# A router and attention front ahead of an expert stage: the stage's first product is issued one body earlier, in other PSUM banks

## The chip, the cores and the metric

The kernel runs on one core of one Trainium2 chip. The metric is the device time of one execution in microseconds (us). Of the kernel before, three runs were timed and their median is given. One further execution was profiled; its trace is what this document reads.

## What is computed

Eight sequences of 256 bytes go through one layer of a small language model (2048 tokens, width 128). The reference, cut to what matters here:

```python
def reference(x, ...):
    h = tok(x)                       # byte embedding and six hashed n-gram embeddings, then a projection
    h = h + attn(layernorm(h))       # per sequence: q, k, v; weights 1 + s + s*s/2 of the scores, causal; Wo
    h = h + ffn(layernorm(h))
    return h

def ffn(x):                          # 8 experts, each takes its 1024 best of all 2048 tokens
    probs = softmax(x @ Wr, axis=0)  # over the tokens
    vals, idx = top_k(probs.T, 1024)
    for e in range(8):
        hid = gelu(x[idx[e]] @ W1[e] + b1[e])      # 128 -> 512
        out[idx[e]] += vals[e] * (hid @ W2[e] + b2[e])
```

The kernel computes each expert's output for all 2048 tokens and multiplies by a weight per token, which is zero for tokens that the expert doesn't take. The choice of tokens is a search on VectorE that goes on beside the expert products.

## The kernel before

Every engine has its own instruction queue, written out by hand; the engines meet through semaphores only. What stands in a queue is done in that order, so an instruction that waits holds up all that is behind it on its engine.

**The front** is a loop of eight bodies, one for each sequence (`BATCH` = 8), on TensorE (PE), ScalarE (ACT) and VectorE (DVE). Body n does the scores and attention of sequence n, the front of sequence n + 1 (`sum_rows`, `encode`, `transpose_x`, `project`), the output projection of n - 1, and transpose and router of n - 2. GpSimd (POOL) gathers the embedding rows, twelve indirect DMAs a sequence. "The second to last body" is body 6 and "the last body" is body 7; behind them comes `tail_only`, with what is left over of sequences 6 and 7.

On PE a body is, in this order: `scores(n, 0)`, `sum_rows(n+1)`, `transpose_x2(n-2)`, `transpose_o(n-1)`, `encode(n+1)`, `scores(n, 1)`, `router(n-2)` (L1120), `transpose_y(n-1)` (L1097), `attend(n, 0)` (L1082), `output_project(n-1)` (L1105), `transpose_x(n+1)` (L1041), `project(n+1)` (L1046 and following), `attend(n, 1)`. ACT squares the scores (`square`, L459, four a body), copies what PE has left in PSUM (`xt_copy` L470, `qk_copies`, `x2_copies`, `yt_copy`, `log_copy`, `o_copy`) and takes the square root of the two variances (`root`). DVE weighs the squared scores, divides (L764), does the moments and normalising, and `low_part` (L781), the low part of the expert stage's input.

**The expert stage.** Products are done in two parts for accuracy: each operand is split into a high part and a low rest, and a product is three matmuls. A unit is one expert and 1024 tokens; there are 16, and each has four `hidden(u, f)` (six matmuls of 512 columns into a pair of PSUM banks, L1124 to L1126) and four `output(u, f)` (six more). Between them ACT does `gelu` (L560) and `high_hidden` (L568), and DVE does `low_hidden` (L830). `g = 4u + f` numbers the hidden products; `ps_hid[g % 2]` is their pair of banks. `hidden(0, 0)` needs the input of sequences 0 to 3 alone, so the first products can be done while the front is still at work: `hidden(0, 0)` and `hidden(0, 1)` stand in body 7, the next ones in `tail_only`.

**Banks.** PSUM has eight banks. In the kernel before 0 to 3 hold what the front projects and transposes, 4 to 7 hold the four heads' scores of a half body (`square` i reads 4 and 5 where i is even, 6 and 7 where it is odd). The hidden pairs are (0, 1) and (6, 7), the outputs gather in (4, 5). The router's logits share bank 2 with the transposed input (`ps_x2`), so `router` waits for DVE's `low_part`, which reads it, too.

**LATE.** Root and reciprocal of the second variance are done on ACT and DVE for sequences below `LATE`, and by one POOL instruction (L437) from there on, so that the table of the square root isn't loaded again behind the first Gelu.

## Time and profile before

| | us |
|---|---|
| median of 3 runs | 362.74 (362.68 to 364.4) |
| the profiled execution, its own time | 361.11 |
| its span in the trace | 359.4 |
| PE busy | 293.1 (82%) |
| DVE busy | 239.9 (67%) |
| ACT busy | 215.8 (60%) |
| POOL busy | 126.3 (35%) |

The span is what the trace covers; 1.7 us of the profiled execution's time lie around it. A busy share is an average over stages that have different limits: up to about 130 us the gathers of POOL set the pace, from about 170 us PE does.

### The profile page before, as it was taken

The page shows a single profiled execution, that of the slowest core. Times are in us where ns is not written, and L with a number is a line of the kernel's source. Part 1 is how long each engine was busy: PE and PEld are TensorE (multiplying, and loading weights), DVE is VectorE, ACT ScalarE, POOL GpSimd, SP SyncE. Part 2 cuts the span into 40 slices and gives each one's busy share as a digit, 9 for nine tenths or more (in the row PEclk, how much of TensorE's full clock was granted, in tenths as well). Part 3 has the DMA queues.
Part 4 walks back from the last instruction along what each step waited for, and adds up shares of the span by engine and source line. Part 5 has one row for each costly group of instructions (what it writes and reads, how often), then busy time and mean ns, then how long its engine had stood idle before and what let it go on. Part 6 is the DMA issues. An engine that isn't in the chain of part 4 may idle for free.

```text
span 359.4 us, 5083 instructions
## 1 busy us (share of the span) xinstructions
PE 293.1 (82%) x1805; PEld 230.4 (64%) x1805; DVE 239.9 (67%) x635; ACT 215.8 (60%) x286; POOL 126.3 (35%) x147
## 2 busy tenths in 40 slices
PE   0056866778768787688999689999999999999994
PEld 0054755657556565456878467777877778777874
DVE  6912353675766647655558828978658698997883
ACT  1203342344634445854998839889897887878740
POOL 5777777777777760001000313105020030300000
PEclk9986898999999999999999969999999999999999
DMA  5552212121212110000000010202564213300003
GB/s 123 170 156 57 53 46 58 49 56 51 54 51 53 51 38 2 2 2 0 0 2 0 1 58 2 58 1 59 222 254 162 67 65 117 119 1 0 2 0 117
DMA packets 13690, 21.35 MB, mean 59 GB/s; under 512 B 2849, under 2 KB 10018, under 8 KB 12578
## 3 DMA queue, kind: packets, MB, share of 16 engines
q1 hardware_dynamic: 10594, 14.74, 12.6%
q0 software_dynamic: 3072, 6.30, 6.8%
q8 instruction: 14, 0.23, 0.3%
q14 instruction: 10, 0.08, 0.1%
HBM read 19.92 MB, written 1.11 MB: 59 GB/s over the span
## 4 chain that ended last, share of the span: by engine, by line
PE 39%; POOL 28%; issue 13%; DVE 10%; ACT 7%; DMA 1%; ACTq 0%
POOL arena L399 22%; PE psum L1124 12%; PE psum L1125 11%; PE psum L1126 11%; POOL arena L390 4%; DVE hid_lo L830 3%; ACT hid L560 3%; ACT hid_hi L568 2%; DVE hits L872 2%; DVE acc L931 1%; DVE part L921 1%; DMA arena<-in_table,index 1%; PE psum L1082 1%; PE psum L1105 1%; POOL w_lo L408 1%
## 5 line engine op out<-in xcount | busy, mean ns | idle before, releaser
L830 DVE TENSOR_TENSOR hid_lo<-hid,hid_hi 128x1024 fp32r<-128x1024 f32 x64 | 81.0, 1268 | 27.9 <-ACT hid_hi L568 27.6
L560 ACT ACTIVATE hid<-psum,b 128x1024 f32<-128x1024 f32 x64 | 71.3, 1114 | 33.3 <-PE psum L1126 33.2
L399 POOL DMA_INDIRECT arena<-in_table,index x84 | 81.5, 971 | 25.6 <-issue 25.6
L568 ACT ACTIVATE hid_hi<-hid 128x1024 fp32r<-128x1024 f32 x64 | 67.8, 1060 | 1.6
L1124 PE MATMUL psum<-x_hi,w_hi 128*128 128x512 f32 x128 | 52.3, 409 | 4.2 <-POOL w_lo L410 4.2
L408 POOL TENSOR_TENSOR w_lo<-w_in,w_hi 128x512 fp32r<-128x512 f32 x6 | 10.9, 1814 | 125.9 <-ACT w_hi L513 125.9
L1124 PE MATMUL psum<-hid_hi,w_hi 128*128 128x512 f32 x128 | 51.9, 406 | 2.6 <-DVE hid_lo L830 1.3
L1126 PE MATMUL psum<-x_lo,w_hi 128*128 128x512 f32 x128 | 50.6, 396 | 0.0
L1125 PE MATMUL psum<-x_hi,w_lo 128*128 128x512 f32 x128 | 50.6, 396 | 0.0
L1125 PE MATMUL psum<-hid_hi,w_lo 128*128 128x512 f32 x128 | 50.3, 393 | 0.0
L1126 PE MATMUL psum<-hid_lo,w_hi 128*128 128x512 f32 x128 | 50.2, 392 | 0.0
L1024 PE MATMUL psum<-arena 128*128 128x128 f32 x192 | 30.1, 311 | 24.0 <-DMA arena<-in_table,index 23.9
L1024 PEld LDWEIGHTS psum<-arena 128*128 128x128 f32 x192 | 26.3, 214 | 27.4 <-DMA arena<-in_table,index 16.9
L459 ACT ACTIVATE arena<-psum 128x768 f32<-128x768 f32 x32 | 25.0, 808 | 17.0 <-PE psum L1063 17.0
L1124 PEld LDWEIGHTS psum<-hid_hi,w_hi 128*128 128x128 f32 x128 | 24.3, 190 | 11.3 <-issue 4.3
L1124 PEld LDWEIGHTS psum<-x_hi,w_hi 128*128 128x128 f32 x128 | 24.6, 192 | 9.8 <-POOL w_lo L410 4.6
L748 DVE SCALAR_TENSOR_TENSOR arena<-arena,tri 128x512 f32<-128x512 f32 x32 | 22.0, 686 | 12.2 <-ACT arena L459 12.2
L1126 PEld LDWEIGHTS psum<-x_lo,w_hi 128*128 128x128 f32 x128 | 24.5, 191 | 5.4
L1126 PEld LDWEIGHTS psum<-hid_lo,w_hi 128*128 128x128 f32 x128 | 24.3, 190 | 5.3
L1125 PEld LDWEIGHTS psum<-x_hi,w_lo 128*128 128x128 f32 x128 | 24.7, 193 | 4.7
L1125 PEld LDWEIGHTS psum<-hid_hi,w_lo 128*128 128x128 f32 x128 | 24.3, 190 | 4.5
L453 ACT ACTIVATE mean_t<-psum 128x256 f32<-128x256 f32 x8 | 3.1, 384 | 36.0 <-PE psum L1024 36.0
(172 smaller groups left out, 419.7 us busy)
## 6 DMA issues: line engine op xcount, KB each, us to landing
w_bc<-weights_scratch SPq DMA_DIRECT2D x8, 1024.0 KB, 5.4
w_in<-in_w SPq DMA_DIRECT2D x16, 256.0 KB, 3.2
arena<-in_table,index POOLq DMA_INDIRECT x96, 2.6
out<-w_bc SPq DMA_DIRECT2D x4, 256.0 KB, 2.3
w_bc<-in_x_flat SPq DMA_DIRECT2D x1, 512.0 KB, 5.7
win_i<-in_windows SPq DMA_DIRECT2D x1, 64.0 KB, 1.9
encb<-in_enc_byte_t SPq DMA_DIRECT2D x1, 64.0 KB
encn<-in_enc_ngram_t SPq DMA_DIRECT2D x1, 64.0 KB
```

The costliest lines, as they stand in the source:

```text
L390: nc.gpsimd.indirect_dma_start(rows[:, 0, a * NG + k, :], None, table, bass.IndirectOffsetOnAxis(ap=index[:, a, k:k + 1], axis=0))\
L399: nc.gpsimd.indirect_dma_start(rows[:, n % 2, a * NG + k, :], None, table, bass.IndirectOffsetOnAxis(ap=index[:, n * HALVES + a, k:k + 1], ...
L408: nc.gpsimd.tensor_tensor(w1_lo[:, par, :], w1_in[:, par, :], w1_hi[:, par, :].bitcast(F32), ALU.subtract)
L459: nc.scalar.activation(probs[:, i, :, :], psum[:, 4 + 2 * (i % 2):6 + 2 * (i % 2), 0:3 * P], ACT.Square, bias=1.0, scale=0.25).then_inc(s[ ...
L560: nc.scalar.activation(hid[:, g % HID_SLOTS, :], ps_hid[g % 2], ACT.Gelu, bias=b1[:, UNIT_ORDER[u][0], f:f + 1]).then_inc(s["hid_ready"], 1)
L568: nc.scalar.activation(hid_hi[:, f, :], hid[:, g % HID_SLOTS, :], ACT.Copy)\
L748: V.scalar_tensor_tensor(out=d, in0=d, scalar=1.0, in1=tri[:].rearrange("p a q -> p (a q)").unsqueeze(1).to_broadcast([P, 2, 2 * P]), op0= ...
L830: V.tensor_tensor(hid_lo[:, f, :], hid[:, g % HID_SLOTS, :], hid_hi[:, f, :].bitcast(F32), ALU.subtract).then_inc(s["low_ready"], 1)
L1024: ins = mm(ps_sums[:, half(a)], rows[:, n % 2, a * NG + k, :], gate_diag[:, a, k, :], start=k == 0, stop=k == NG - 1)
L1124: mm(o, wh, xh, start=first, stop=False)
L1125: mm(o, wl, xh, start=False, stop=False)
L1126: return mm(o, wh, xl, start=False, stop=last)
```

## The change

`hidden(0, 0)` is moved from body 7 into body 6, ahead of `attend(6, 0)`, and every hidden and output product of unit 0 and the first two hidden ones of unit 1 move forward with it by one place. So that it finds free banks there, the pairs of banks are dealt anew: even hidden products go to (4, 5), as soon as the third square of body 6 has read them, odd ones to (0, 1), the outputs to (6, 7). The logits of sequences 0 to 4 go to bank 0, so their router no longer waits for `low_part`; in its place `transpose_x` waits for the logits' copy and `output_project` for `low_part`. On ACT the first Gelu stands behind the fourth square of body 6 and ahead of `xt_copy(7)`, and `high_hidden(0, 0)` behind `qk_copies(7)`. `LATE` falls by one, so that sequence 5's root is POOL's as well. No arithmetic is added or removed.

```diff
-LATE = BATCH - 2
+LATE = BATCH - 3
...
-            return psum[0:EXPERTS, 3 if n == BATCH - 1 else 2, 0:SEQ]
-
-        ps_hid = [psum[:, 2 * pair:2 * pair + 2, :].rearrange("p b t -> p (b t)") for pair in (0, 3)]
-        ps_out = psum[:, 4:6, :].rearrange("p b t -> p (b t)")
+            return psum[0:EXPERTS, 0 if n < BATCH - 3 else 3 if n == BATCH - 1 else 2, 0:SEQ]
+
+        ps_hid = [psum[:, 2 * pair:2 * pair + 2, :].rearrange("p b t -> p (b t)") for pair in (2, 0)]
+        ps_out = psum[:, 6:8, :].rearrange("p b t -> p (b t)")
...
                 if n + 1 < BATCH:
                     copy_sums(n + 1)
-                else:
-                    act.wait_ge(s["in_ffn"], 48)
-                    gelu(0, 0)
                 if n >= 2:
                     x2_copies(n - 2)
-                if n + 1 == BATCH:
-                    high_hidden(0, 0)
                 square(n, 2)
...
                 square(n, 3)
+                if n + 2 == BATCH:
+                    act.wait_ge(s["in_ffn"], 48)
+                    gelu(0, 0)
                 if n + 1 < BATCH:
                     xt_copy(n + 1)
                 if 0 < n <= LATE:
                     root(n - 1, 1, "stats2_ready", "std2_ready")
                 if n + 1 < BATCH:
                     qk_copies(n + 1)
+                    if n + 2 == BATCH:
+                        high_hidden(0, 0)
                 else:
                     gelu(0, 1)
+                    high_hidden(0, 1)
                 o_copy(n)
...
             def transpose_x(n):
                 pe.wait_ge(s["xn_ready"], n + 1)
+                if n >= 3:
+                    pe.wait_ge(s["log_ready"], n - 2)
...
             def router(n):
-                if n == BATCH - 1:
-                    pe.wait_ge(s["x2_ready"], 2 * n + 1)
-                else:
+                pe.wait_ge(s["x2_ready"], 2 * n + 1)
+                if n < BATCH - 3:
+                    pe.wait_ge(s["sums_ready"], n + 4)
+                elif n < BATCH - 1:
                     pe.wait_ge(s["x2_ready"], 2 * n + 2)
                     pe.wait_ge(s["xlo_ready"], n + 1)
...
                 if g == 0:
+                    pe.wait_ge(s["sq_ready"], 4 * (BATCH - 2) + 3)
+                if g == 1:
                     pe.wait_ge(s["v_ready"], BATCH)
                     pe.wait_ge(s["qk_ready"], 3 * BATCH)
+                if g == 2:
+                    pe.wait_ge(s["sq_ready"], 4 * (BATCH - 1) + 3)
...
                 scores(n, 0)
                 if n + 1 < BATCH:
                     sum_rows(n + 1)
+                else:
+                    hidden(0, 1)
                 if n >= 2:
                     transpose_x2(n - 2)
-                if n + 1 == BATCH:
-                    hidden(0, 0)
...
                     transpose_y(n - 1)
+                if n + 2 == BATCH:
+                    hidden(0, 0)
                 attend(n, 0)
...
                 else:
-                    hidden(0, 1)
+                    hidden(0, 2)
                 attend(n, 1)
...
             def tail_only():
 
+                output(0, 0)
                 transpose_x2(BATCH - 2)
                 transpose_o(BATCH - 1)
-                hidden(0, 2)
+                hidden(0, 3)
                 router(BATCH - 2)
                 transpose_y(BATCH - 1)
-                output(0, 0)
+                output(0, 1)
                 output_project(BATCH - 1)
-                hidden(0, 3)
-                output(0, 1)
-                transpose_x2(BATCH - 1)
                 hidden(1, 0)
                 output(0, 2)
+                transpose_x2(BATCH - 1)
+                hidden(1, 1)
+                output(0, 3)
                 router(BATCH - 1)
```

DVE's `low_hidden` of units 0 and 1 move forward likewise; in particular `low_hidden(0, 2)`, which stood between `tail_moments(7)` and `tail_normalise(7)`, now stands ahead of both.

Where PE stands in the second to last body, from the router (operand `wr`) on; `xn_t,wq` is the projection of sequence 7. Before:

```order
L1120 MATMUL psum<-xn_t,wr 8x256
L1097 MATMUL psum<-ident,y 128x128 x2
L1082 MATMUL psum<-arena,v_a 32x256 x4
L1082 MATMUL psum<-arena,v_a 32x128 x4
L1105 MATMUL psum<-wo,y_t 128x128 x2
L1041 MATMUL psum<-ident,xn 128x128 x2
L1046 MATMUL psum<-xn_t,wq 128x256
```

And in the changed kernel, whose line numbers are some ten higher:

```order
L1134 MATMUL psum<-xn_t,wr 8x256
L1107 MATMUL psum<-ident,y 128x128 x2
L1138 MATMUL psum<-x_hi,w_hi 128x512
L1139 MATMUL psum<-x_hi,w_lo 128x512
L1140 MATMUL psum<-x_lo,w_hi 128x512
L1138 MATMUL psum<-x_hi,w_hi 128x512
L1139 MATMUL psum<-x_hi,w_lo 128x512
L1140 MATMUL psum<-x_lo,w_hi 128x512
L1092 MATMUL psum<-arena,v_a 32x256 x4
L1092 MATMUL psum<-arena,v_a 32x128 x4
L1118 MATMUL psum<-wo,y_t 128x128 x2
L1049 MATMUL psum<-ident,xn 128x128 x2
```

The six matmuls of `hidden(0, 0)` have come between the transposes of y and the attention.

PE in the last body, from the transposes of x2 (`ident,xn`) on. Before:

```order
L1111 MATMUL psum<-ident,xn 128x128 x2
L1124 MATMUL psum<-x_hi,w_hi 128x512
L1125 MATMUL psum<-x_hi,w_lo 128x512
L1126 MATMUL psum<-x_lo,w_hi 128x512
L1124 MATMUL psum<-x_hi,w_hi 128x512
L1125 MATMUL psum<-x_hi,w_lo 128x512
L1126 MATMUL psum<-x_lo,w_hi 128x512
L1090 MATMUL psum<-ident,o_t 128x128 x4
L1065 MATMUL psum<-qk 128x2x128 x4
L1063 MATMUL psum<-qk 128x128 x4
L1120 MATMUL psum<-xn_t,wr 8x256
```

In the changed kernel, from the end of the scores (`qk`) on:

```order
L1073 MATMUL psum<-qk 128x128 x4
L1138 MATMUL psum<-x_hi,w_hi 128x512
L1139 MATMUL psum<-x_hi,w_lo 128x512
L1140 MATMUL psum<-x_lo,w_hi 128x512
L1138 MATMUL psum<-x_hi,w_hi 128x512
L1139 MATMUL psum<-x_hi,w_lo 128x512
L1140 MATMUL psum<-x_lo,w_hi 128x512
L1124 MATMUL psum<-ident,xn 128x128 x2
L1100 MATMUL psum<-ident,o_t 128x128 x4
L1075 MATMUL psum<-qk 128x2x128 x4
L1073 MATMUL psum<-qk 128x128 x4
L1134 MATMUL psum<-xn_t,wr 8x256
```

The hidden product here is now `hidden(0, 1)`, the next in number, and it stands ahead of the transposes of x2; a hidden product is still found behind `output_project`, and it is `hidden(0, 2)`.

ACT from the copy of the logits (`w_bc`) in body 6 on, up to the first Gelu of the kernel before. Before:

```order
L490 ACTIVATE w_bc<-psum 8x256
L503 ACTIVATE y_t<-psum 128x256
L459 ACTIVATE arena<-psum 128x768
L470 ACTIVATE xn_t<-psum 128x256
L464 ACTIVATE std<-vareps 128x2
L476 ACTIVATE qk<-psum 128x256
L478 ACTIVATE qk<-psum,head_mask 128x256 x2
L497 ACTIVATE o_t<-psum 128x512
L459 ACTIVATE arena<-psum 128x768 x2
L560 ACT_TABLE_LOAD
L560 ACTIVATE hid<-psum,b 128x1024
```

In the changed kernel, up to the copies of x2 in body 7:

```order
L490 ACTIVATE w_bc<-psum 8x256
L503 ACTIVATE y_t<-psum 128x256
L459 ACTIVATE arena<-psum 128x768
L561 ACT_TABLE_LOAD
L561 ACTIVATE hid<-psum,b 128x1024
L470 ACTIVATE xn_t<-psum 128x256
L476 ACTIVATE qk<-psum 128x256
L478 ACTIVATE qk<-psum,head_mask 128x256 x2
L569 ACTIVATE hid_hi<-hid 128x1024
L497 ACTIVATE o_t<-psum 128x512
L459 ACTIVATE arena<-psum 128x768 x2
L485 ACTIVATE xn_t<-psum 128x256
```

The table load and the first Gelu have come ahead of the copy into `xn_t`, the root (`std`) of sequence 5 is gone, `high_hidden` stands ahead of the copy of o, and behind the two squares the copies of x2 follow at once.

## Rows read from the trace of the kernel before

**Rows 1.** The page's first line: span of the profiled execution.

```profile
span 359.4 us, 5083 instructions
```

**Rows 2.** Busy us (instructions) of PE, PEld, DVE, ACT, POOL by stretch; then PEclk, DMA.

```profile
32.00:36.00 4.00, 3.29 (x12) 2.32 (x10) 0.11 (x1) 1.29 (x4) 3.09 (x4) 0.50 0.20 55
115.30:130.60 15.30, 11.65 (x122) 9.12 (x121) 9.70 (x34) 7.10 (x16) 11.64 (x13) 1.00 0.20 53
146.60:149.00 2.40, 0.06 (x5) 0.05 (x2) 0.87 (x3) 2.39 (x5) 0.00 (x0) 1.00 0.01 3
150.60:155.00 4.40, 4.34 (x26) 3.15 (x26) 2.91 (x10) 0.60 (x1) 0.43 (x1) 0.61 0.02 4
```

**Rows 3.** PE's waits from 130 to 176 us: total us, times, longest.

```profile
PE psum L1120 <- DVE x_lo L781: 3.3, 2, 2.3
PE psum L1082 <- ACT y_t L503: 1.3, 2, 0.7
PE psum L1111 <- DVE xn L711: 1.1, 1, 1.1
PE psum L1046 <- ACT xn_t L470: 0.5, 1, 0.5
PE psum L1024 <- DMA arena<-in_table,index: 1.7, 1, 1.7
```

**Rows 4.** Timeline, second to last body: start us, us, engine, line [idle before <-releaser].

```profile
135.80 0.81 ACT L459 ACTIVATE arena<-psum 128x768 f32<-128x768 f32 x1 [1.65 <-PE psum L1063]
...
136.63 0.59 PE L1120 MATMUL psum<-xn_t,wr 128*8 128x256 f32 x2 [0.95 <-DVE x_lo L781]
...
138.15 0.86 PE L1082 MATMUL psum<-arena,v_a 128*32 128x256 f32 x16 [0.56 <-ACT y_t L503]
...
139.49 0.38 PE L1041 MATMUL psum<-ident,xn 128*128 128x128 f32 x2
...
139.91 0.38 ACT L470 ACTIVATE xn_t<-psum 128x256 f32<-128x256 f32 x1 [1.20 <-PE psum L1041]
```

**Rows 5.** Timeline, last body.

```profile
143.70 0.48 PE L1124 MATMUL psum<-x_hi,w_hi 128*128 128x512 f32 x1
...
143.70 1.52 ACT L459 ACTIVATE arena<-psum 128x768 f32<-128x768 f32 x2 [0.33 <-PE psum L1063]
...
145.18 0.60 PE L1090 MATMUL psum<-ident,o_t 128*128 128x128 f32 x4
...
145.42 1.28 ACT L560 ACT_TABLE_LOAD   x1 [0.20 <-PE psum L1126]
...
146.65 0.42 DVE L764 TENSOR_TENSOR y<-psum,rden 128x256 f32<-128x256 f32 x1
...
146.71 1.11 ACT L560 ACTIVATE hid<-psum,b 128x1024 f32<-128x1024 f32 x1
...
148.25 1.07 ACT L568 ACTIVATE hid_hi<-hid 128x1024 fp32r<-128x1024 f32 x1
...
148.41 0.42 DVE L781 TENSOR_TENSOR x_lo<-psum,x_hi 128x256 fp32r<-128x256 f32 x1 [1.33 <-ACT x_hi L486]
...
148.98 0.59 PE L1120 MATMUL psum<-xn_t,wr 128*8 128x256 f32 x2 [2.34 <-DVE x_lo L781]
```

**Rows 6.** Timeline behind the last body: POOL's two roots, and the point of comparison.

```profile
154.56 0.73 POOL L437 TENSOR_TENSOR rstd<-vareps,neg_half 128x2 f32<-128x2 f32 x1 [21.53 <-DVE vareps L702]
...
163.74 1.22 DVE L830 TENSOR_TENSOR hid_lo<-hid,hid_hi 128x1024 fp32r<-128x1024 f32 x1
...
163.91 1.60 POOL L437 TENSOR_TENSOR rstd<-vareps,neg_half 128x2 f32<-128x2 f32 x1 [8.61 <-DVE vareps L702]
...
166.20 0.44 PE L1111 MATMUL psum<-ident,xn 128*128 128x128 f32 x2 [1.10 <-DVE xn L711]
...
175.61 0.39 PE L1124 MATMUL psum<-hid_hi,w_hi 128*128 128x512 f32 x1
```

**Rows 7.** Timeline, the first matmul that waits for expert 2's split weights.

```profile
207.65 0.79 PE L1124 MATMUL psum<-x_hi,w_hi 128*128 128x512 f32 x1 [4.22 <-POOL w_lo L410]
```

More of the change, by code:

```diff
@@ L230, in lm_layer @@
         ps_ahead = psum[:, 2, SEQ + 6:SEQ + 7]
-        ps_final = [psum[:, bank, :] for bank in (2, 3, 0, 1)]
+        ps_final = [psum[:, bank, :] for bank in (2, 3, 4, 5)]
         def sem_set(*names):
@@ L578, in tail_only @@
             def tail_only():
-                high_hidden(0, 1)
+                gelu(0, 2)
                 x2_copies(BATCH - 2)
+                high_hidden(0, 2)
                 yt_copy(BATCH - 1)
-                gelu(0, 2)
                 log_copy(BATCH - 2)
-                high_hidden(0, 2)
                 gelu(0, 3)
+                high_hidden(0, 3)
+                gelu(1, 0)
                 x2_copies(BATCH - 1)
-                high_hidden(0, 3)
+                high_hidden(1, 0)
+                gelu(1, 1)
                 log_copy(BATCH - 1)
+                high_hidden(1, 1)
             def key_exp():
@@ L601, in _ @@
             for u in range(1, UNITS):
-                gelu(u, 0)
-                high_hidden(u, 0)
-                gelu(u, 1)
+                if u > 1:
+                    gelu(u, 0)
+                    high_hidden(u, 0)
+                    gelu(u, 1)
                 if u <= HELD_UNITS:
                     hold(u - 1)
-                high_hidden(u, 1)
+                if u > 1:
+                    high_hidden(u, 1)
                 gelu(u, 2)
@@ L835, in tail_only @@
                 chain = tail_chain(BATCH - 1)
+                low_hidden(0, 1)
                 divide(BATCH - 1)
                 low_part(BATCH - 2)
-                low_hidden(0, 1)
+                low_hidden(0, 2)
                 tail_moments(BATCH - 1, chain)
-                low_hidden(0, 2)
                 tail_normalise(BATCH - 1, chain)
+                low_hidden(0, 3)
                 maximum(BATCH - 2)
                 low_part(BATCH - 1)
-                low_hidden(0, 3)
+                low_hidden(1, 0)
                 maximum(BATCH - 1)
@@ L853, in _ @@
             V.tensor_scalar(neg_mx[:], neg_mx[:], -1.0, None, ALU.mult).then_inc(s["neg_mx_ready"], 1)
-            low_hidden(1, 0)
+            low_hidden(1, 1)
             dve.wait_ge(s["key_mm"], 1)
@@ L859, in _ @@
             V.tensor_copy(neg_m[:], ps_max).then_inc(s["neg_m_ready"], 1)
-            low_hidden(1, 1)
             V.tensor_copy(cand[:], marks[:, 0, :]).then_inc(link.sem, 1)
@@ L1056, in scores @@
                     pe.wait_ge(s["sq_ready"], 4 * n + 2 * odd)
+                if n + 1 == BATCH and not odd:
+                    pe.wait_ge(s["hid_ready"], 1)
                 for second in range(2):
@@ L1101, in output_project @@
                 pe.wait_ge(s["yt_ready"], n + 1)
-                if n:
+                if n > BATCH - 3:
                     pe.wait_ge(s["log_ready"], n)
+                elif n:
+                    pe.wait_ge(s["x2_ready"], 2 * n)
+                    pe.wait_ge(s["xlo_ready"], n)
                 for a in range(HALVES):
@@ L1153, in output @@
                 pe.wait_ge(s["low_ready"], u * FT + f + 1)
+                if u == 0 and f == 0:
+                    pe.wait_ge(s["sq_ready"], 4 * BATCH)
                 if u and f == 0:
@@ L1262, in _ @@
                     sum_counts(step - 1)
-                hidden(u, 1)
-                output(u - 1, 3)
+                if u > 1:
+                    hidden(u, 1)
+                    output(u - 1, 3)
+                hidden(u, 2)
                 if u == 1:
                     keys()
-                hidden(u, 2)
                 if FIRST_SEARCH <= u < TIES_UNIT:
```

2 lines of the change are left out of this document (removed).

## The prediction

> **What bounds the kernel now.** I read the chain of work that ended last, then PE's waits, then the timeline. The span is 359.4 us [rows 1]; the execution itself took 361.11 us. Up to the gathered rows of sequence 7, which PE takes up at about 132.5 us, POOL's gathers set the pace: a body takes 15.3 us and PE is busy for 11.65 of it [rows 2], so nothing saved inside an earlier body can come out at the end. From about 170 us PE itself is the bound and its queue is nearly closed. What the change can win lies between: there PE waits for a chain through ACT and DVE, and these waits are listed [rows 3]: 3.3 us for the low part of x ahead of the router, 1.3 for the copy of y, 1.1 for the last normalising, 0.5 for the copy of x. (The 1.7 us for the gathers stand ahead of the stretch and stay.) There is one more loss. PE stands still from 146.6 to 149.0 (0.06 us busy), and from 150.6 to 155.0 its granted clock is 0.61 in the mean [rows 2]: 78% of 4.4 us, 3.4 us, on the lower level of 1.2 GHz, while it was busy for 4.34 us. That is 1.7 us lost. All listed losses: 3.3 + 1.3 + 1.1 + 0.5 + 1.7 = 7.9 us.
>
> **How I count.** From the last `sum_rows` to the first matmul of `output(1, 0)`, which starts at 175.61 in the kernel before [rows 6], PE has the same instructions in both kernels, in another order: hidden 0 to 6, the outputs of unit 0, the rest of the front and the keys. So its time there changes by its waits and its clock alone. Behind that point the two queues agree, nothing is tied to an absolute time, and the gain is carried to the end. I go through the waits of the changed kernel one by one.
>
> **Body 6, router and first product.** The router waited 0.95 us for the low part and started at 136.63 [rows 4]. Its logits now go to bank 0, so it starts at about 135.68; router and transposes of y are then issued by about 136.4. `hidden(0, 0)` needs the third square, which ends at 136.61 [rows 4]; with some 0.1 us for the semaphore it starts at 136.72. Wait: about 0.35 us. Issuing a hidden product takes PE 1.48 us (first matmul 143.70, next instruction 145.18 [rows 5]), so `attend(6, 0)` stands at 138.20. Before, it started at 138.15 after 0.56 us of waiting for the copy of y [rows 4], which now lies behind the hidden product. The product is therefore free for PE: up to `transpose_x(7)` (139.49 before [rows 4]) everything is within 0.05 us of its old time.
>
> **Body 6, ScalarE.** This is the price. In the kernel before the table load began 1.72 us and the Gelu 3.01 us after the first matmul of its product, and the Gelu took 1.11 us [rows 5]. Counted from 136.72: table 138.44, Gelu 139.73 to 140.84. `xt_copy(7)` stands behind it and starts at about 140.74, where it started at 139.91 [rows 4]. PE's wait for it grows from 0.5 to about 1.3 us, and everything behind, projection and scores of the last sequence, is 0.83 us late. Next, `high_hidden(0, 0)` (1.07 us [rows 5]) stands ahead of the copy of o and the first two squares of body 7; ACT had 0.33 us of idle time there [rows 5] and the copy of o waited, too, so I let 0.8 of it be absorbed: the squares start some 1.1 us late, at 144.8, and end at 146.3.
>
> The Trainium skill ("ScalarE: Activation LUTs", What ACT_TABLE_LOAD costs) gives 1.28 us for a load and 1.38 us for a drain with it. The trace agrees on the load (1.28 us) and shows no room for the drain: 0.20 us of idle before it, and the Gelu starts 1.29 us after the load does [rows 5]. By the page's drain, an estimate, `xt_copy` would be another 1.4 us late and the result 359.0.
>
> **Body 6, POOL.** Sequence 5's root is now one POOL instruction. The two rows of it are 0.73 and 1.60 us [rows 6]. DVE waits for it, and the values of sequence 7 stand behind it on DVE; `hidden(0, 1)` waits for these. They need `attend(6, 1)` as well, which ends late at about 143.5, while the root at 1.60 us holds DVE until some 143.8. `hidden(0, 1)` is due at 144.3. I cost it at nothing; past 1.7 us each us of it is a us.
>
> **Body 7.** `hidden(0, 0)` stood at 143.70 behind 0.2 us of transposes; `hidden(0, 1)` stands ahead of them and 0.83 us later, at 144.3. It gives PE 1.48 us of work while ACT squares: 145.8. Then, by about what these groups took before, both transposes until 146.5 and the second scores until 147.5. Between the two squares and the next free moment of DVE lay two weighings and the division: squares ended at 145.22, the division at 146.65 + 0.42 = 147.07 [rows 5], 1.85 us. From 146.3 that is 148.15, and `low_part(5)` can run at once, since the copies of x2 no longer stand behind table load and Gelu. It ran at 148.41 [rows 5] and now runs at 148.1 to 148.5; the router starts at 148.6 against 148.98. PE's idle time ahead of it is 147.5 to 148.6: 1.2 us for 2.34. The copy of y behind it costs about 0.5 for 0.7. From there PE has `hidden(0, 2)`, `output(0, 0)` and so on, with what they need long since there.
>
> **The clock.** The bodies before show 1.00 with 3.65 us of idle time in 15.3, in pieces of up to 1.7 us (the wait for the gathers [rows 3]). The longest piece in the count is now 1.3 us, so I take 1.00 throughout, and the 1.7 us are won.
>
> **The last normalising.** `transpose_x2(7)` waited 1.10 us. POOL's root for it took 1.60 us and ran from 163.91, beside DVE's `low_hidden` of 163.74 to 164.96; the other one, with no such neighbour, took 0.73 [rows 6]. The changed order puts `low_hidden(0, 2)` ahead of both parts, DVE is idle during the root, and I take 0.73: wait 0.3 us (1.1 if it is 1.60 again).
>
> **Sum.** Waits after: 0.35 + 1.2 + 0.5 + 1.3 + 0.3 = 3.65 us, for 7.9 before: 4.25 won. Two smaller waits of some 0.4 us each, of the transposes of o and of the last output projection, are left out above, and hidden products now cover them: another 0.8. About 5.1 us in all; `output(1, 0)` should start at 170.5. The later wait for expert 2's split weights (4.22 us [rows 7]) hangs on ACT and POOL relative to PE and stays. Execution 361.11 - 5.1 = 356.0; the median of the three runs lies 1.6 above the profiled execution, so 362.74 - 5.1 = **357.6 us**. Bounds: POOL at 1.60 and half of the small gaps come back, 3.9 us won, 358.9; ScalarE with no late squares, all small gaps closed, 6.8 won, 355.9. A measurement tells about 0.5% (1.8 us) from no change.
>
> **Rivals.**
> 1. *The clock still falls in body 7.* Two pieces of 1.2 and 0.5 us lie close together there, as 2.34 and 0.7 did. For it: the lower level has followed on such idle time once [rows 2]. Against: earlier bodies with longer pieces stayed at 1.00. Price 1.7 us: 359.3. Chance 0.13.
> 2. *ScalarE paces the time from 154 to 171.* It then has some 13.8 us of work in 17, since Gelus, high parts and copies now stand closer. If its late copies hold PE up in three or four places, half of the gain goes: 360.2. Against: 3 us of slack. Chance 0.08.
> 3. *A table switch stands still first*, for about as long as a second load (1.28 us [rows 5]): xt_copy is that much later and nothing absorbs it: 357.6 + 1.3 = 358.9. The idle 0.20 us of the row speaks against it. Chance 0.03. That is the drain of the page named above.
> 4. *Slower than before.* ScalarE's delay leaves PE waiting at 139.9 and its clock falls there and stays low through the thin work of body 7, as in the start-up, where 3.29 us busy in 4.00 ran at 0.50 [rows 2]. PE's work from 141.2 to 155 is about 12 us at full speed; at half it takes 12 more, and the waits there absorb 1.7: 357.6 + 10.6 = 368.2. It decides from 6.9 us on (5.1 won and 1.8 to be told), that is from 13.8 us at the low level. Against: after 150.6 it was low for 3.4 us only. Chance 0.03.
> 5. *The move isn't taken up:* `hidden(0, 0)` is held by something else (banks or input) and shoves `attend(6, 0)` back by its 1.48 us, which uses up a third of the gain, and the Gelu's path likewise: about 361. Chance 0.04.
>
> **Numbers.** The forecast has 0.69, its own range 355.9 to 358.9. With the clock (0.13) and part of ScalarE's case the range 355.9 to 359.9 holds 8 in 10 or somewhat more. Faster by over 0.5% (under 360.9): forecast, clock, table, most of ScalarE's case and part of the fifth: 0.91. Within 0.5%: 0.05. Slower: 0.04.
>
> **What would show it.** In the profile of the changed kernel: the router of body 6 at 135.7 with no wait for x_lo; the first Gelu at 139.7 and the copy of x at 140.7; PE idle for about 1.2 us ahead of the router of body 7; PEclk 1.00 from 140 to 170; POOL's third root at 0.73 us; `output(1, 0)` at 170.5; a span of 354.3 us. The prediction is wrong if PE's idle time behind `transpose_x(7)` is well over 1.3 us, if DVE and not ACT turns out to be what body 7 waits for, or if the stretch behind 184 us, taken over unchanged, is longer.

## The result, and the profile after

The changed kernel takes 357.81 us in the median of 4 runs (357.74 to 357.89), against 362.71 for the kernel before in the 4 runs beside it (362.25 to 364.4). The ratio is 0.9857, with a 95% interval of [0.9825, 0.9888]: 4.9 us won, where 5.1 were forecast. The profiled execution took 357.74 us. All ratios in this document leave out executions more than 1.5% above the fastest of their kernel (three of the twelve of e1 below and one of e3's), while the medians are of all executions; without these four e1's is 362.92 and e3's 357.89.

The page of the changed kernel, span and granted clock in 40 slices of 8.9 us:

```profile
span 356.0 us, 5089 instructions
...
PEclk9986898998799998999999879999999999999999
```

The span is 3.4 us shorter than in [rows 1]. The 8 in the 16th slice (133.5 to 142.4 us) will matter below; the 7 in the 11th lies where the gathers set the pace. PE's waits of the changed kernel from 130 to 171 us, the stretch that answers to [rows 3] (total us, times, longest):

```profile
PE psum L1030 <- DMA arena<-in_table,index: 2.7, 2, 1.6
PE psum L1054 <- ACT xn_t L470: 1.2, 1, 1.2
PE psum L1134 <- DVE x_lo L787: 1.1, 1, 1.1
PE psum L1092 <- ACT y_t L503: 0.6, 1, 0.6
PE psum L1124 <- DVE xn L717: 0.2, 1, 0.2
```

Behind the gathers PE waits 3.1 us in four places, for which the prediction had 3.65 in five. The timeline shows each; first the second to last body, to be read beside [rows 4]:

```profile
134.02 1.21 PE L1030 MATMUL psum<-arena 128*128 128x128 f32 x4 [1.57 <-DMA arena<-in_table,index]
...
137.86 0.71 PE L1075 MATMUL psum<-qk 32*128 32x256 f32 x8
...
138.72 0.60 PE L1134 MATMUL psum<-xn_t,wr 128*8 128x256 f32 x2
...
139.83 0.47 PE L1138 MATMUL psum<-x_hi,w_hi 128*128 128x512 f32 x1
...
141.39 0.86 PE L1092 MATMUL psum<-arena,v_a 128*32 128x256 f32 x16
141.54 1.28 ACT L561 ACT_TABLE_LOAD   x1 [0.51 <-PE psum L1140]
...
142.83 1.11 ACT L561 ACTIVATE hid<-psum,b 128x1024 f32<-128x1024 f32 x1
143.84 0.38 ACT L470 ACTIVATE xn_t<-psum 128x256 f32<-128x256 f32 x1
...
144.27 0.70 PE L1054 MATMUL psum<-xn_t,wq 128*128 128x256 f32 x2 [1.17 <-ACT xn_t L470]
```

The router waits for nothing, the first product starts 0.14 us behind the end of the transposes of y (139.25 + 0.44), table load and Gelu start 1.71 and 3.00 us behind the product (as in [rows 5], where it is 1.72 and 3.01), and the price is PE's 1.17 us in front of the projection. The last body of the changed kernel, beside [rows 5], and the last of POOL's roots, beside [rows 6]:

```profile
147.43 0.50 PE L1138 MATMUL psum<-x_hi,w_hi 128*128 128x512 f32 x1
...
150.82 0.42 DVE L770 TENSOR_TENSOR y<-psum,rden 128x256 f32<-128x256 f32 x1
151.16 0.41 DVE L787 TENSOR_TENSOR x_lo<-psum,x_hi 128x256 fp32r<-128x256 f32 x1
...
151.72 0.59 PE L1134 MATMUL psum<-xn_t,wr 128*8 128x256 f32 x2 [1.11 <-DVE x_lo L787]
...
164.95 0.69 POOL L437 TENSOR_TENSOR rstd<-vareps,neg_half 128x2 f32<-128x2 f32 x1 [7.96 <-DVE vareps L708]
...
166.33 0.44 PE L1124 MATMUL psum<-ident,xn 128*128 128x128 f32 x2 [0.17 <-DVE xn L717]
...
172.87 0.50 PE L1138 MATMUL psum<-hid_hi,w_hi 128*128 128x512 f32 x1
...
204.24 0.79 PE L1138 MATMUL psum<-x_hi,w_hi 128*128 128x512 f32 x1 [4.23 <-POOL w_lo L410]
```

ACT goes from the two squares straight to the copies of x2; the division ends at 151.24, and `low_part` follows at once. What does not fit is the first row of all. PE was granted these levels there (windows; columns as in [rows 2]):

```profile
133.00:134.00 1.00, 0.00 (x0) 0.00 (x0) 0.00 (x0) 0.00 (x0) 0.86 (x4) 1.00 0.26 66
134.00:135.00 1.00, 0.98 (x4) 0.98 (x5) 0.00 (x0) 0.00 (x0) 0.38 (x2) 0.53 0.00 0
135.00:136.00 1.00, 1.00 (x7) 1.00 (x6) 0.00 (x0) 0.69 (x3) 0.00 (x0) 0.50 0.00 0
136.00:137.00 1.00, 1.00 (x7) 1.00 (x6) 0.41 (x2) 0.36 (x2) 0.00 (x0) 0.50 0.00 0
137.00:138.00 1.00, 1.00 (x10) 0.88 (x13) 0.47 (x3) 0.00 (x0) 0.00 (x0) 0.76 0.00 0
```

PE waits for the last gathers of sequence 7, and as their rows arrive its clock goes to the level of 1.2 GHz for 3.4 us (the shares below 1.00, added up and divided by the half that is lost). In the last body, where it was 0.61 before [rows 2], it now stays up.

**Where the time went, stage by stage.** Four starts on PE cut every trace into comparable pieces: the last `sum_rows` of sequence 7 (S), `scores(6, 1)` (C), `output(1, 0)` (O) and the matmul that waits for expert 2's split weights (W). Before, they stand at 132.47, 134.74, 175.61 and 207.65; after, at 134.02, 137.86, 172.87 and 204.24. C to O holds all that the change moves.

| us | S at | S to C | C to O | O to W | W to end | span |
|---|---|---|---|---|---|---|
| before | 132.47 | 2.27 | 40.87 | 32.04 | 151.75 | 359.4 |
| changed | 134.02 | 3.84 | 35.01 | 31.37 | 151.76 | 356.0 |
| difference | +1.55 | +1.57 | -5.86 | -0.67 | +0.01 | -3.4 |

The last gathered rows came 1.55 us later in this execution, the fall of the clock behind them cost 1.57, the stretch from C to O gave 5.86 and the stage of the keys 0.67. In that last stage PE of the kernel before waits for `hid_lo` twice, 0.27 us at 184.62 and 0.10 at 187.77; the timeline of the kernel before at the first of them:

```profile
183.95 0.40 PE L1126 MATMUL psum<-x_lo,w_hi 128*128 128x512 f32 x1
184.62 0.50 PE L1124 MATMUL psum<-hid_hi,w_hi 128*128 128x512 f32 x1 [0.27 <-DVE hid_lo L830]
```

The start comes 0.67 us behind the one before it, where 0.23 is usual: 0.44 lost, and by the same count 0.11 at the second. The changed kernel has no such place; PE is busy for 20.00 of the 20 us from 180 on.

### The profile page after: what moved, and what is told of

It is laid out like the page before. It is cut to its first block, busy times and chain, and to the rows that moved or that the text cites. A ratio compares the mean times of both kernels' runs of the same rounds, so it can differ in the third digit from the quotient of the medians.

```text
span 356.0 us, 5089 instructions
## 1 busy us (share of the span) xinstructions
PE 295.3 (83%) x1805; PEld 233.1 (65%) x1805; DVE 238.2 (67%) x634; ACT 214.4 (60%) x285; POOL 127.5 (36%) x148
## 3 DMA queue, kind: packets, MB, share of 16 engines
HBM read 19.92 MB, written 1.11 MB: 59 GB/s over the span
## 4 chain that ended last, share of the span: by engine, by line
PE 43%; POOL 28%; issue 13%; DVE 9%; ACT 5%; DMA 1%; ACTq 0%
POOL arena L399 23%; PE psum L1138 13%; PE psum L1140 12%; PE psum L1139 12%; POOL arena L390 4%; DVE hid_lo L836 2%; ACT hid L561 2%; ACT hid_hi L569 2%; DVE acc L937 1%; DVE hits L878 1%; DVE part L927 1%; DMA arena<-in_table,index 1%; POOL w_lo L408 1%; PE psum L1134 1%; POOL w_lo L410 1%
## 5 line engine op out<-in xcount | busy, mean ns | idle before, releaser
L399 POOL DMA_INDIRECT arena<-in_table,index x84 | 83.1, 989 | 25.6 <-issue 25.6
L1030 PE MATMUL psum<-arena 128*128 128x128 f32 x192 | 31.3, 317 | 25.7 <-DMA arena<-in_table,index 25.7
```

Of the source, the lines that this page charges most:

```text
L399: nc.gpsimd.indirect_dma_start(rows[:, n % 2, a * NG + k, :], None, table, bass.IndirectOffsetOnAxis(ap=index[:, n * HALVES + a, k:k + 1], ...
L1030: ins = mm(ps_sums[:, half(a)], rows[:, n % 2, a * NG + k, :], gate_diag[:, a, k, :], start=k == 0, stop=k == NG - 1)
```

## The experiments

Two readings went into them. **A**: C to O is a sum of separate terms (the router's wait, the moved product, POOL's last root, the fall of the clock), each there whatever the others do. **B** is in each run the reading that speaks against it, as its expectation says. The twelve runs were made in three sets, each on another chip; the kernel before had medians of 362.38, 362.16 and 363.14 beside them. The stages of all profiles, as above:

| us | S at | S to C | C to O | O to W | W to end | span | median |
|---|---|---|---|---|---|---|---|
| e1_router_free | 134.86 | 2.27 | 38.58 | 32.01 | 150.98 | 358.7 | 363.62 |
| e2_router_waits | 132.18 | 2.27 | 35.67 | 31.34 | 151.14 | 352.6 | 355.6 |
| e3_root_beside_low | 133.03 | 2.27 | 35.94 | 31.32 | 151.04 | 353.6 | 357.97 |
| e4_before_filler | 134.44 | 2.27 | 39.37 | 32.00 | 152.22 | 360.3 | 360.17 |
| e5_filler_at_gathers | 133.86 | 2.27 | 35.02 | 31.36 | 150.89 | 353.4 | 355.74 |
| e6_early_table | 134.21 | 2.27 | 34.36 | 31.58 | 152.48 | 354.9 | 358.82 |
| e7_banks_old_order | 133.01 | 2.27 | 41.13 | 32.00 | 151.99 | 360.4 | 363.54 |
| changed_again | 134.33 | 2.27 | 35.03 | 31.36 | 151.81 | 354.8 | 356.61 |
| e8_low_part_first | 135.13 | 2.27 | 33.77 | 31.58 | 153.35 | 356.1 | 358.18 |
| changed_third | 134.37 | 3.76 | 35.01 | 31.37 | 151.69 | 356.2 | 357.26 |
| before_again | 133.27 | 2.27 | 41.87 | 32.06 | 151.73 | 361.2 | (one run) 363.01 |
| e6_again | 134.64 | 3.71 | 34.38 | 31.57 | 153.30 | 357.6 | (one run) 359.39 |

One kernel's runs spread by a standard deviation of 0.9 to 2.2 us, its stages hardly at all as long as PE's clock does the same in them: the changed kernel has 35.01, 35.03 and 35.01 from C to O, at 2.4 GHz throughout. Where the clock differs the stage does too (before 40.87, before_again 41.87). So a term of under 1 us is read from the stages, and the medians say only what a whole kernel is worth. Ratio and medians are two summaries of the same scattered executions and part by up to 0.5% (e2 has 0.9864, its medians 0.981).

The last stage shows the clock as well. Behind the wait for expert 2's weights it is low for about 3.5 us in e1, e2, e3, e5 and e6 (0.89 granted from 200 to 216 us) and for about 6.7 us in all others (0.79). Apart from the three profiles with the early table (e6, e6_again, e8), W to end is 150.9 to 151.1 us in the first group and 151.7 to 152.2 in the second. Before and changed are both in the second.

**The kernel before with its clock kept up.** PE gets eight transposes inside the gap of the last body: as soon as the first Gelu is done, 1.24 us into the gap, they write to bank 0, which that Gelu has read. They take 1.09 us.

```diff
+                if n + 1 == BATCH:
+                    pe.wait_ge(s["hid_ready"], 1)
+                    filler(8)
```

> The kernel before with eight more transposes of a constant into free columns, 0.9 us of TensorE work that nobody reads, put ahead of the router of body 7, where TensorE was idle for 2.34 us; they wait for the first Gelu to be done. Theory A (the clock fell in body 7 because of that idle time, and that cost 1.7 us): the granted clock is 1.00 from 150 to 155 and the result is 1.3 to 1.7 us under the kernel before (361.0 to 361.4). Theory B (the clock's fall lay beside ScalarE's and VectorE's chain and cost nothing): under 0.3 us. Theory C: the fall doesn't hang on this piece of idle time and is still there.

Measured: 360.17 us (361.0 to 361.4 expected by A), ratio 0.9967 [0.9934, 1.0], C to O 39.37. Its windows through the last body:

```profile
148.00:150.00 2.00, 0.76 (x17) 0.56 (x10) 0.98 (x5) 1.99 (x4) 0.00 (x0) 1.00 0.00 0
150.00:152.00 2.00, 1.91 (x12) 1.03 (x11) 1.10 (x2) 2.00 (x5) 0.00 (x0) 1.00 0.02 4
```

The clock stays at 2.4 GHz, and C to O is 40.87 - 39.37 = 1.50 us shorter, for which the prediction had 1.7. Not all waits are separate from the clock, though. Up to the last body they stay as long; behind it PE now waits 0.79 us for the normalising of sequence 6, where the kernel before only had 0.38 for the copy of o. First e4, then before:

```profile
157.10 0.44 PE L1111 MATMUL psum<-ident,xn 128*128 128x128 f32 x2 [0.79 <-DVE xn L711]
```

```profile
156.81 0.66 PE L1090 MATMUL psum<-ident,o_t 128*128 128x128 f32 x4 [0.38 <-ACT o_t L497]
```

In the kernel before PE, slowed down, comes too late to meet that wait. The 3.4 us at the lower level cost it some 1.9 us of busy time (33.79 us from C to O, 31.90 in e1, which has the same instructions at 2.4 GHz), and 0.4 of that is given back by waits. So reading A does not hold for the clock: its fall is worth 1.5 us in a kernel that has this wait, and by these numbers up to 1.9 in one that covers it (an estimate, no run has that alone).

**The router freed, nothing else.** The kernel before with the logits of sequences 0 to 4 in bank 0 and the waits that go with it:

```diff
-            return psum[0:EXPERTS, 3 if n == BATCH - 1 else 2, 0:SEQ]
+            return psum[0:EXPERTS, 0 if n < BATCH - 3 else 3 if n == BATCH - 1 else 2, 0:SEQ]
```

> The kernel before with one part of the change alone: the logits of sequences 0 to 4 in bank 0, so the router of body 6 doesn't wait for low_part. Order of all products as before. Theory A (each wait on the chain of body 6 counts): the router starts at once, 0.95 us earlier, and the copy of y behind it with it; attend(6, 0) starts 0.5 to 0.9 us earlier and the result is 0.5 to 0.9 us under the kernel before (361.8 to 362.2). Theory B (the bank and router part is only there to make room, its wait was hidden by the copy of y and the fourth square): under 0.2 us. If A holds with 0.9, a fifth of the 4.9 us gained is the router's; if B, the gain is the moved product's.

Measured: 363.62 us, ratio 1.002 [0.9973, 1.0066]. Here the two scales part. C to O is 0.79 under e4's, as A says, while the median that A gave (361.8 to 362.2) was missed; 0.79 us cannot show among executions from 359.23 to 365.49. PE waits 0.78 us for the normalising of sequence 6 here, too, as in e4. Its router of the last body, and the levels granted around it:

```profile
150.58 0.59 PE L1126 MATMUL psum<-xn_t,wr 128*8 128x256 f32 x2 [2.34 <-DVE x_lo L781]
```

```profile
148.00:150.00 2.00, 0.24 (x11) 0.04 (x4) 0.64 (x2) 1.99 (x5) 0.00 (x0) 1.00 0.00 0
150.00:152.00 2.00, 0.96 (x4) 0.32 (x4) 1.47 (x2) 2.00 (x4) 0.00 (x0) 1.00 0.02 4
```

This is the gap of 2.34 us of [rows 5], to the hundredth, and the clock does not fall behind it.

**The router's wait put back into the changed kernel**, the same edit the other way round:

```diff
-                if n > BATCH - 3:
+                if n:
                     pe.wait_ge(s["log_ready"], n)
-                elif n:
-                    pe.wait_ge(s["x2_ready"], 2 * n)
-                    pe.wait_ge(s["xlo_ready"], n)
```

> The changed kernel with that part undone: all logits but the last sequence's in bank 2 again, the router of body 6 waits for low_part as before; the order is the changed one. Theory A: the router starts some 0.6 us late in its place, hidden(0, 0), the first Gelu and xt_copy(7) follow, and PE has more idle time behind transpose_x(7): 0.4 to 0.9 us over the changed kernel (358.2 to 358.7). Theory B: the wait is swallowed by the wait for the third square: under 0.2 us over it.

Measured: 355.6 us, ratio 0.9864 [0.9816, 0.9911]; C to O 35.67, 0.66 more than the changed kernel. Its row, beside the changed kernel's 138.72 without a wait:

```profile
136.34 0.59 PE L1129 MATMUL psum<-xn_t,wr 128*8 128x256 f32 x2 [0.95 <-DVE x_lo L787]
```

0.95 us of wait return and 0.66 of them arrive at O, which is what A says of the stage; the median that it gives, 358.2 to 358.7, was missed. That its median is the lowest of all measured says how little a median tells here: its profile has gathers 1.8 us earlier than the changed kernel's and no fall of the clock.

**POOL's last root beside a large DVE instruction.** In the changed kernel `low_hidden(0, 3)` goes between the last moments and the last normalising:

```diff
                 tail_moments(BATCH - 1, chain)
-                tail_normalise(BATCH - 1, chain)
                 low_hidden(0, 3)
+                tail_normalise(BATCH - 1, chain)
```

> The changed kernel with DVE's low_hidden(0, 3) put between tail_moments(7) and tail_normalise(7), as low_hidden(0, 2) stood in the kernel before, so that POOL's last root runs beside it. Theory A (POOL is slowed by a large DVE instruction at the same time): the last root takes 1.6 us and not 0.7, transpose_x2(7) waits about 1.1 us and not 0.2, and the result is 0.7 to 1.0 us higher (358.5 to 358.8). Theory B (the 1.60 us of before was chance): the root stays at 0.7, DVE is late by the rest of low_hidden alone, 0.4 us, result 0.3 to 0.5 us higher.

Measured: 357.97 us, ratio 0.9903 [0.9868, 0.9937]; C to O 35.94, 0.93 more. POOL's last root, and DVE beside it:

```profile
162.40 1.59 POOL L437 TENSOR_TENSOR rstd<-vareps,neg_half 128x2 f32<-128x2 f32 x1 [7.96 <-DVE vareps L708]
```

```profile
162.23 1.22 DVE L836 TENSOR_TENSOR hid_lo<-hid,hid_hi 128x1024 fp32r<-128x1024 f32 x1
164.03 0.60 DVE L717 TENSOR_SCALAR xn<-h,mv,rstd 128x128 f32<-128x128 f32 x2 [0.58 <-POOL rstd L437]
```

The neighbour makes the difference between 0.69 and 1.59 us, and all of it reaches PE (its wait for `xn` is 1.1 us again). The Trainium skill ("GPSIMD Engine Reference", Specifications) states that GpSimd contends with DVE instructions that have two inputs in SBUF; `hid_lo<-hid,hid_hi` has two, and the trace agrees with 1.59 for 0.69 us.

**PE kept busy while the gathers land.** The changed kernel with eight transposes ahead of the second and the third group of rows of `sum_rows(7)`:

```diff
+                    if n == BATCH - 1 and group:
+                        filler(8)
```

> The changed kernel with twice eight transposes of a constant into free columns (0.9 us each time, read by nobody) in the two waits for the last sequence's gathered rows. In the profiled execution of the changed kernel the clock was at 0.50 from 134 to 137 us, right behind such a wait. Theory A (that fall came of this piece of idle time): the clock is 1.00 from 130 to 140 in the profile, the way from the last sum_rows to the second scores of body 6 takes 2.3 us and not 3.8, and over many executions the median is up to 1.5 us lower than the changed kernel's. Theory B (where the clock falls is decided by something that differs between executions, and it fell there once by chance): stage times as in the other runs, median within 0.5 us of the changed kernel's.

Measured: 355.74 us, ratio 0.9868 [0.9799, 0.9937]. Clock at 1.00 from 130 to 170, S to C 2.27, C to O 35.02. That is what A says; but changed_again, below, has the same without any filler. The run shows the filler to be harmless, not that it is what kept the clock up.

**The table loaded early.** In the changed kernel a Gelu of one column is put behind the copies of x2 of body 6, and the root of sequence 7's front goes to POOL:

```diff
+                if n + 2 == BATCH:
+                    act.wait_ge(s["in_ffn"], 48)
+                    nc.scalar.activation(early[:], b1[:, 0, 0:1], ACT.Gelu)
```

> The changed kernel with the Gelu's table loaded ahead: a Gelu of one column stands behind the copies of x2 in body 6, and the root of sequence 7's front is POOL's instead of ScalarE's, so that no square root stands behind it. Theory A (ScalarE's 1.28 us table load in front of xt_copy(7) is what PE's 1.17 us of idle time there consists of): that wait falls to 0.5 us, everything behind it comes 0.7 us earlier, second scores of body 6 to output(1, 0) in 34.3 us instead of 35.0, and the result is 0.5 to 0.8 us under the changed kernel's. Theory B (POOL's root takes longer than ScalarE's and DVE's, 0.73 us for 0.4, and holds up transpose_x(7), or body 7 waits for DVE anyway): no gain, 35.0 or more.

Measured: 358.82 us, ratio 0.9927 [0.9894, 0.9959]. C to O is 34.36, 0.65 less, and PE's wait ahead of the projection 0.47 instead of 1.17:

```profile
135.91 1.28 ACT L536 ACT_TABLE_LOAD   x1
137.20 0.20 ACT L536 ACTIVATE early<-b 128x1 f32<-128x1 f32 x1
```

A is right in the stage, and yet the kernel is slower than the changed one (358.82 us, and 356.61 for changed_again beside it). O to W is 0.2 us longer, and W to end is 152.48 with the clock low for 3.5 us, where the kernels without this edit have 150.9 to 151.1, and 153.30 in e6_again with 6.7 us, where they have 151.7 to 152.2. In the groups of PE by line from 215 to 340 us (last figures: busy us, mean ns) the matmuls themselves are longer; the changed kernel, then e6:

```profile
L1138 PE MATMUL psum<-x_hi,w_hi 128*128 128x512 f32 x88 | 34.6, 393 | 0.0
L1140 PE MATMUL psum<-x_lo,w_hi 128*128 128x512 f32 x88 | 34.3, 389 | 0.0
```

```profile
L1144 PE MATMUL psum<-x_hi,w_hi 128*128 128x512 f32 x88 | 35.1, 398 | 0.0
L1146 PE MATMUL psum<-x_lo,w_hi 128*128 128x512 f32 x87 | 34.4, 396 | 0.0
```

Five to seven ns on each, which fits the 1.1 to 1.6 us. The only thing e6 and e8 add there is the column `early`, which shifts every SBUF buffer allotted behind it by 4 bytes a partition. That this is the cause was argued from the code and not tried.

**The banks without the move.** e1 with the hidden pairs at (0, 1) and (4, 5) (the change has the same two in the other order), the outputs at (6, 7), and all products in their old places:

```diff
-        ps_hid = [psum[:, 2 * pair:2 * pair + 2, :].rearrange("p b t -> p (b t)") for pair in (0, 3)]
-        ps_out = psum[:, 4:6, :].rearrange("p b t -> p (b t)")
+        ps_hid = [psum[:, 2 * pair:2 * pair + 2, :].rearrange("p b t -> p (b t)") for pair in (0, 2)]
+        ps_out = psum[:, 6:8, :].rearrange("p b t -> p (b t)")
```

> The kernel before with all of the change's banks and waits and none of its order: hidden pairs (0, 1) and (4, 5), outputs in (6, 7), logits of sequences 0 to 4 in bank 0. Theory A (the banks alone give only the router's wait, the moved product gives the rest): from the second scores of body 6 to output(1, 0) 38.6 us where the clock stays up (40.1 where it falls in body 7), as with the router alone. Theory B (the new pairs free earlier and let the hidden products of body 7 go on without the move): under 38.0 us.

Measured: 363.54 us, ratio 1.0062 [1.0025, 1.01]; C to O 41.13. The banks win nothing by themselves; by the ratio the kernel is even 0.6% slower than before, more than its 0.26 us in the stage, and why is not shown. Its waits in the last body and behind it are e1's (2.3 us for the low part, 1.1 for the last normalising) but for the 0.78 that a slowed PE does not meet, and the rest is the clock, which fell behind the same gap of 2.34 us and stayed down longer than in [rows 2]:

```profile
148.00:150.00 2.00, 1.27 (x4) 0.41 (x4) 1.32 (x2) 2.00 (x4) 0.00 (x0) 0.75 0.01 4
150.00:152.00 2.00, 1.44 (x17) 0.68 (x16) 1.84 (x5) 1.08 (x2) 0.00 (x0) 0.50 0.00 0
...
154.00:156.00 2.00, 2.00 (x9) 1.14 (x11) 1.08 (x7) 0.04 (x1) 0.73 (x1) 0.55 0.00 0
```

From 152 to 154 us, not shown, it is 0.50 as well; by the same count as above that makes 6.8 us at 1.2 GHz. Against e1's 38.58 it costs 2.55 us; A had allowed for 1.5.

**The changed kernel twice more, and before once more**, to see what is the kernel's and what the execution's:

> The changed kernel itself on this chip, as the reference of the others. Expected: 35.0 us from the second scores of body 6 to output(1, 0), 31.3 from there to the wait for expert 2's weights; the time of the last gather anywhere between 132.2 and 134.9 us; 0.985 to 0.988 of the kernel before.

> The changed kernel once more, as the reference on this chip. Stage times as in the run before: 35.0 and 31.4 us; what differs is the last gather's time and where the clock falls.

> The kernel before once more, one profile. Theory A (the last gather's time and the place of the clock's fall differ from execution to execution): gather not at 132.5 but anywhere from 132.2 to 134.9; from the second scores of body 6 to output(1, 0) 40.9 us if the clock falls in body 7 again and 39.3 if not. Theory B (they belong to the build): 132.5 and 40.9 again.

Measured: 356.61 (ratio 0.987 [0.9818, 0.9922]), 357.26 (0.9845 [0.9789, 0.9902]) and one run of 363.01 us. The changed kernel's C to O and O to W repeat to 0.02 us. Its fall of the clock at the gathers is in the third profile, and not in the second; the windows of changed_third:

```profile
134.00:136.00 2.00, 1.63 (x7) 1.63 (x8) 0.00 (x0) 0.37 (x1) 0.76 (x3) 0.56 0.00 0
136.00:138.00 2.00, 2.00 (x13) 2.00 (x11) 0.85 (x3) 0.67 (x3) 0.00 (x0) 0.58 0.00 0
```

and of changed_again, where PE did no more from 130 to 134 us (0.95 + 0.74 us; changed_third 1.73):

```profile
130.00:132.00 2.00, 0.95 (x8) 0.76 (x8) 1.67 (x4) 0.64 (x1) 1.42 (x2) 1.00 0.12 33
132.00:134.00 2.00, 0.74 (x7) 0.55 (x5) 0.00 (x0) 0.00 (x0) 1.86 (x6) 1.00 0.24 66
134.00:136.00 2.00, 1.67 (x14) 1.62 (x15) 0.23 (x2) 0.92 (x3) 0.72 (x3) 1.00 0.00 0
```

The third profile pays 3.76 - 2.27 = 1.49 us for it and its span is 1.4 us longer. before_again fell in the last body like before, but for 6.8 us, and its C to O is 41.87, neither of the two values that its expectation gives.

**A better version?** e6 with `low_part(5)` ahead of the division in the last body, so that the router there waits less:

```diff
+                if n + 1 == BATCH:
+                    low_part(n - 2)
```

> The changed kernel with the early table and, in body 7, DVE's low_part(5) ahead of divide(6), so that the router of body 7 is done in PE's idle time and not between the division and the transposes of y. Theory A (the chain of body 7 is division, then low part and router, then transposes of y; the router's 0.5 us is on it): PE's wait ahead of the router falls to 0.3 us, another of 0.4 to 0.6 comes up ahead of the transposes of y, and from the second scores of body 6 to output(1, 0) it takes 33.9 us for 34.4 with the early table alone and 35.0 of the changed kernel. Theory B (PE is held by something else behind it): 34.4. In the median over executions 1.1 us less than the changed kernel, if what differs between builds outside this stretch doesn't hide it, as it did with the early table alone.

> The early table once more, one profile. Stage times the same within 0.1 us (34.4 and 31.6). Theory A (its high median comes of gathers and clock outside the stretch and differs from execution to execution): the last gather's time moves by more than 0.3 us from 134.21. Theory B (the build has late gathers): 134.2 again.

Measured: 358.18 us, ratio 0.9884 [0.9826, 0.9943], and one run of 359.39. C to O of e8 is 33.77, the shortest of all and 1.24 under the changed kernel's; PE's wait for the low part is down from 1.1 to 0.3 us:

```profile
PE psum L1142 <- DVE x_lo L793: 0.3, 1, 0.3
```

A fits the stage (33.9 expected), though the new wait ahead of the transposes of y is 0.15 us and not 0.4 to 0.6. W to end is 153.35, and takes the gain back. Neither version beats the changed kernel in the median. The same reordering without `early` was not run.

## Why the prediction was right

**The chain of starts.** Counted from C, which frees both traces from the gathers (before: 134.74, changed: 137.86), the prediction's points came out like this:

| us behind C | forecast | measured |
|---|---|---|
| router of body 6 | 0.94 | 0.86 |
| `hidden(0, 0)` | 1.98 | 1.97 |
| `attend(6, 0)` | 3.46 | 3.53 |
| first Gelu | 4.99 | 4.97 |
| `xt_copy(7)` | 6.00 | 5.98 |
| router of the last body | 13.86 | 13.86 |
| `output(1, 0)` | 35.76 | 35.01 |

Up to the last body's router each step is right to 0.1 us, the third square's wait too, though it is not in the list of waits: the product starts where it was forecast, 0.14 us behind the end of the transposes. O comes 0.75 us earlier than forecast. Over all of C to O, PE was busy for 33.79 us before and for 31.81 after: 2.0 us less, where the prediction had 1.7 for the clock. It was idle for 7.1 us before and for 3.2 after: 3.9 less, where the prediction had 3.35 (3.65 for 7.0). The first product waits 0.14 for 0.35, the projection 1.17 for 1.3, the last normalising 0.17 for 0.3, and that is most of it.

**The decomposition, as the runs show it.** Of the 5.86 us: the fall of the clock in the kernel before 1.50 (e4), the router 0.79 (e4 to e1) or 0.66 (e2), POOL's last root 0.93 (e3). The remaining 2.6 to 2.8 are the moved products. The waits of e1 and of the changed kernel, both at 2.4 GHz, show which: the last body's low part 2.34 to 1.11, the copies of y 1.51 to 0.56, the normalising of sequence 6 0.78 to nothing, the copy of the logits 0.42 to nothing, less the 0.69 that the projection waits longer and 0.14 for the first product, 2.55 in all. The wait for sequence 6 was not in the prediction's list and could not be: the slowed PE of the trace before did not meet it. No single run has the moved products alone, so this last term is a remainder.

**The clock: the step that failed.** The prediction counted 1.7 us as won for good, and gave 0.13 to a fall in the last body, because "earlier bodies with longer pieces stayed at 1.00". That was read from one body, 115.3 to 130.6 us. The page of the kernel before has a fall in an earlier body, in the 7th slice:

```profile
PEclk9986898999999999999999969999999999999999
```

From 55 to 59 us the granted clock is 0.57, beside two waits of 1.86 and 1.69 us for gathered rows (they end at 53.14 and 55.99), as happened to the changed kernel at 134. The size was about right, 1.50. But the gain is not fixed to the gap. The gap of 2.34 us was followed by the lower level in before, before_again and e7, and not in e1; of the eight profiles of kernels in the new order without a filler at the gathers, three (changed, changed_third, e6_again) fell between 134 and 138 us, in front of the work that was moved, and cost 1.5 us there; others fell elsewhere (changed_again between 100 and 115). What keeps one execution at 2.4 GHz with the same instructions stays open. So does how much of the 4.9 us is the clock's: in the first pair of profiles it is 1.50 - 1.57, nothing, in changed_again against before it is 1.50, and against before_again 2.5.

**Two things not forecast, and some luck.** The stage of the keys gave 0.67 us that were put at nothing; the two lost waits for `hid_lo` are 0.55 of them. And in the profiled pair the gathered rows took back 1.55. POOL's 84 gathers of one line took longer in the changed kernel's execution, with the same idle time between them (busy us, mean ns, idle us; before, then changed):

```profile
L399 POOL DMA_INDIRECT arena<-in_table,index x84 | 81.5, 971 | 25.6 <-issue 25.6
```

```profile
L399 POOL DMA_INDIRECT arena<-in_table,index x84 | 83.1, 989 | 25.6 <-issue 25.6
```

Over the fourteen profiles this mean goes from 968 (e2) to 1002 ns (e1, e8), and S with it from 132.18 to 135.13 us, early and late in both orders. So the new order as such does not delay them. Whether a build does stays open: one kernel's profiles lie within 0.35 us (changed), 0.43 (e6) and 0.80 (before) of each other, much less than the 2.95 between kernels.

The span of 356.0 missed the forecast of 354.3 by 1.7: 1.55 + 1.57 - 0.75 - 0.67 = 1.7. That the median missed by 0.2 only is in part luck. The prediction added the same 1.6 us to the profiled execution's time on both sides, since that of before lay 1.6 under its median; that of the changed kernel lies 0.07 under its own. One error of 1.6 to 1.7 made up for the other. The median of before may well stand for executions like before_again (its span is 361.2), whose clock is low for 6.8 us in the last body; their stages are not on record, so this is not shown.

**The wait behind.** Expert 2's split weights: 4.23 us for 4.22, and W to end 151.76 for 151.75. What was gained at O was carried to the end in full.

**The rivals.** The slower one (a fall that lasts through the thin work) did not come: the longest lower stretch seen between 130 and 200 us is 6.8 us (e7, before_again), half of the 13.8 it needed. (Its price was added up wrongly: 12 - 1.7 is 10.3 and not 10.6, so 367.9 us for 368.2.) ScalarE did not hold PE up between 154 and 171. The table switch did not stand still: the Gelu starts 1.29 us behind the load, in e6 too. The move was taken up, and `attend(6, 0)` starts 3.53 us behind C for 3.41 before, no shove of 1.48.

## What to carry to other kernels

Cut the trace at instructions that both kernels share and compare stages: here they repeat to 0.02 us where the clock is the same, while whole executions differ by several us, so a term of 0.7 us can be read from one profile and not from twelve runs. Where the clock differs, look at the waits again: a slowed engine hides waits that come back when it is fast. Moving independent work into the gap where PE waits for another engine pays by the waits it covers; look for what the moved work puts in front of the next link of the chain (here table load and Gelu ahead of one copy, 0.7 us), which was the largest cost. A fall of PE's clock seen once in a trace is no fixed item of the sum: take its size from the row, and only a share of it as gain.

## What the runs showed of the hardware

- The lower level came and went with the same instructions around it: behind a gap of 2.34 us three times in four, for 3.4 to 6.8 us, at a cost of 1.5 us (before against e4) to 2.55 us (e7 against e1).
- POOL's root of 128x2 takes 0.69 to 0.73 us alone and 1.59 to 1.60 beside DVE's 128x1024 subtraction of two SBUF tensors.
- POOL's indirect gathers took 968 to 1002 ns in the mean of 84, by profile, and PE could take up the last rows between 132.18 and 135.13 us accordingly.
- The products of x (512 columns) took 395 to 399 ns in the mean in the two kernels with one more 4-byte column among their buffers, and 389 to 393 in before and changed; for the 264 of them from 215 to 340 us, 6 ns on each make 1.6 us. The cause was not tested.
